# Fetching 59 row tiles with SyncE instead of GpSimd, with ScalarE starting the streaming transfers, in a two-layer graph network

**Profile.** How to read it: one execution, slowest core, us unless ns; L and a number is a source line. 1 busy time by engine, 2 the same in 40 slices (tenths; PEclk the granted TensorE clock), 3 DMA queues, 4 the chain that set the end, 5 groups by cost and what they waited for, 6 DMA issues and landing times. The chain is left out here.

```text
span 4321.3 us, 26539 instructions
## 1 busy us (share of the span) xinstructions
PE 2265.6 (52%) x6940; PEld 1200.3 (28%) x6940; DVE 2703.3 (63%) x4176; ACT 1719.3 (40%) x1950; POOL 3205.1 (74%) x3383
## 2 busy tenths in 40 slices
PE   4766876777777776666623333333333333333345
PEld 2433433443433443344611111111111111111124
DVE  6545454455454544444537787777877778777896
ACT  2222222222222222222215565555655556555572
POOL 5777777777777777777667777777777777777775
PEclk7676566566666556655556566666666666666666
DMA  5454454454454445454124444444444444444452
GB/s 183 153 168 154 153 163 158 153 168 154 153 167 154 153 152 170 153 160 122 55 72 138 165 166 156 149 154 165 166 156 144 159 166 163 156 140 165 159 176 84
DMA packets 180246, 653.36 MB, mean 151 GB/s; under 512 B 62544, under 2 KB 62924, under 8 KB 165503
## 3 DMA queue, kind: packets, MB, share of 16 engines
q1 hardware_dynamic: 71377, 485.49, 31.4%
q0 software_dynamic: 107968, 165.26, 14.9%
q10 hardware_dynamic: 750, 0.91, 0.1%
HBM read 379.26 MB, written 272.16 MB: 151 GB/s over the span
## 5 line engine op out<-in xcount | busy, mean ns | idle before, releaser
L409 POOL DMA_INDIRECT h_src<-h_tab,sources x1612 | 1528.5, 948 | 518.9 <-issue 480.0
L937 POOL DMA_INDIRECT fetched<-tab,sources x1612 | 1523.5, 945 | 491.2 <-issue 491.2
L1214 PE MATMUL zb_ps<-fetched,ident 128*128 128x496 f32 (+7 forms) x440 | 408.1, 1019 | 1061.9 <-DMA fetched<-tab,sources 1061.9
L438 PE MATMUL hw<-w_twice,soft 128*128 128x128 f32 x1612 | 528.9, 427 | 589.1 <-DVE msg L594 589.0
L572 DVE TENSOR_SCALAR zc<-z,b1h 128x512 f32<-128x512 f32 x248 | 161.4, 651 | 856.4 <-PE z L423 854.8
L438 PEld LDWEIGHTS hw<-w_twice,soft 128*128 128x128 f32 x1612 | 384.7, 295 | 956.2 <-issue 931.5
L481 ACT ACTIVATE lg<-zc 128x512 f32<-128x512 f32 x248 | 136.5, 550 | 1246.5 <-DVE zc L572 1245.7
L1087 DVE TENSOR_TENSOR_SCAN units<-mask,zb_ps 128x512 f32<-128x512 f32 (+7 forms) x220 | 255.4, 1161 | 440.9 <-PE zb_ps L1214 425.1
L440 PE MATMUL hw<-w_twice,edge 128*128 128x128 f32 x1612 | 471.2, 392 | 0.0
L973 ACT ACTIVATE wt<-wt 128x496 f32<-128x496 f32 (+7 forms) x220 | 130.9, 595 | 801.5 <-DVE wt L1090 800.8
L1210 PE MATMUL zb_ps<-units,ident 128*128 128x496 f32 (+7 forms) x440 | 309.8, 797 | 245.2 <-DVE pw_ps L1091 239.2
(11 more groups left out here) (214 smaller groups left out, 3358.4 us busy)
## 6 DMA issues: line engine op xcount, KB each, us to landing
rbf<-in_rbf_t SPq DMA_DIRECT2D x62, 1664.0 KB, 9.5
s<-rows SPq DMA_DIRECT2D x48, 1984.0 KB, 7.0
edge<-in_ef_t SPq DMA_DIRECT2D x62, 832.0 KB
v<-zeros SPq DMA_DIRECT2D x62, 832.0 KB
s<-rows SPq DMA_DIRECT2D x62, 832.0 KB, 4.5
vin<-v SPq DMA_DIRECT2D x48, 992.0 KB, 5.0
maxima<-max_rows SPq DMA_DIRECT2D x48, 992.0 KB, 4.5
h_src<-h_tab,sources POOLq DMA_INDIRECT x1612
```

The source lines that it names most:

```text
L409: nc.gpsimd.indirect_dma_start(g[k % 2][:, t, :], None, d.h1_tab, bass.IndirectOffsetOnAxis(m.sources[:, edge_at:edge_at + 1], 0)).then_in ...
L438: nc.tensor.matmul(out[:, at:at + P], soft[k % 2][:, col:col + P], m.w2_twice[:, :], start=(r == 0), stop=False, skip_group_check=True)
L937: nc.gpsimd.indirect_dma_start(g[k % G2][:, t, :], None, d.tab2, bass.IndirectOffsetOnAxis(m.sources[:, edge_at:edge_at + 1], 0)).then_inc ...
L1214: nc.tensor.matmul(out[:, :, 1:], m.ident[:, :], g[k % G2][:, 0:SIZES2[k], c].rearrange("p t c -> p c t"), start=False, stop=True, skip_gr ...
```

**Starting point.**

| | before |
|---|---|
| time, median of 3 | 4322.94 us (4322.81 to 4323.14) |
| profiled execution | 4323.15 us, span 4321.3 us |
| POOL (GpSimd) busy | 3205.1 us, 74% |
| DVE (VectorE) busy | 2703.3 us, 63% |
| PE (TensorE) busy | 2265.6 us, 52% |
| ACT (ScalarE) busy | 1719.3 us, 40% |
| DMA | 653.36 MB, mean 151 GB/s |

**Reference program.**

```python
# layer 0: message passing
h = softplus_b05(rbf @ W1 + b1) @ W2 + b2       # rbf: 206250 x 128
m = new_node[src] * h + (edge_f @ W3 + b3)      # edge_f: 206250 x 64
out = jax.ops.segment_sum(m, dst, num_segments=N)
# layer 1: attention by channel
ef = concatenate([features[src], features[dst]], axis=-1)
att = relu(ef @ W_lin.T + b_lin)
mx = segment_max(att, dst); ex = exp(att - mx[dst])
den = segment_sum(ex, dst); alpha = ex / den[dst]
new = segment_sum(alpha * ef, dst) @ W_out.T + b_out
```

**Change tried.** SyncE no longer starts the streaming transfers; ScalarE does, in its own order of work. SyncE instead fetches the last tile of every second full message chunk (30 tiles) and of three in five full softmax chunks (29 tiles), row by row, with 128 transfers per tile whose addresses it loads into registers, 32 at a time. GpSimd leaves these tiles out. The message chunks become 61 of 26 tiles and three of 12, 8 and 6. GpSimd issues its first 12 node gathers before the barrier into the node phase, and the first nine softmax gathers before the barrier out of it. In setup, SyncE stores the table before it loads W2 and W3, and the search table is loaded after the barrier. `b_out` goes through the last matmul as a row of ones instead of a VectorE addition.

```diff
+SIZES = [K] * 61 + [12, 8, 6]
+EARLY = SECTIONS[0][1]
+EARLY2 = 8
+ROWS_AT_ONCE = 32
+FETCHED1 = [k for k in range(CHUNKS) if k % 2 and SIZES[k] == K]
+FETCHED2 = [k for k in range(CHUNKS2) if k % 5 in (1, 2, 4) and SIZES2[k] == K2]
...
+def fetch_rows(nc, sp, at, row, table, tile, landed):
+    size = tile.shape[1] * 4
+    by_byte = table.bitcast(mybir.dt.uint8).rearrange("n c -> (n c)").unsqueeze(0)
+    for p0 in range(0, P, ROWS_AT_ONCE):
+        _, starts = nc.values_load_multi_w_load_instructions(
+            at[row:row + 1, p0:p0 + ROWS_AT_ONCE], engines=[mybir.EngineType.SP], min_val=0, max_val=(NODES_PAD - 1) * size,
...
+        for p, start in enumerate(starts, p0):
+            sp.dma_start(tile[p:p + 1, :].bitcast(mybir.dt.uint8), by_byte[:, bass.ds(start, size)]).then_inc(landed, 16)
...
@@ sum_phase, SyncE
+            sp.wait_ge(s.row_at_ready, 2)
+            for i, k in enumerate(FETCHED1):
                 if k >= 2:
...
+                    sp.wait_ge(s.msg_ready, GROUP_AT[k - 1])
+                fetch_rows(nc, sp, m.row_at1, i, d.h1_tab, g[k % 2][:, SIZES[k] - 1, :], s.fetched1_in[k % 2])
@@ sum_phase, GpSimd
-                for t in range(SIZES[k]):
+                for t in range(SIZES[k] - (k in FETCHED1)):
...
+            pool.wait_ge(s.indices_ready, 1)
+            pool.wait_ge(s.rows1_stored, 16 * CHUNKS)
+            for b in range(EARLY):
+                nc.gpsimd.indirect_dma_start(m.agg_early[:, b, :], None, d.s1,
+                                             bass.IndirectOffsetOnAxis(m.last_i[:, b:b + 1], 0)).then_inc(s.agg_in[0], 16)
@@ sum_phase, ScalarE
+            def after_scan(k):
+                to_rows(k)
+                store(k)
+                if k + 2 < CHUNKS:
+                    load_edge(k + 2)
+                zero_v(k)
...
+                if n == STEP_AT[k + 1] - 1 and k + 2 < CHUNKS:
+                    load_rbf(k + 2)
@@ sum_phase, VectorE
+                if k in FETCHED1 and n + 1 == STEP_AT[k + 1]:
+                    dve.wait_ge(s.fetched1_in[k % 2], 16 * P * len([j for j in FETCHED1 if j <= k and j % 2 == k % 2]))
@@ node_phase, GpSimd
+            pool.wait_ge(s.tab_stored, 16 * len(SECTIONS))
...
+            for t in range(EARLY2):
+                nc.gpsimd.indirect_dma_start(fetched[:, t, :], None, d.tab2,
+                                             bass.IndirectOffsetOnAxis(m.sources[:, t:t + 1], 0)).then_inc(s.gather2_in[0], 16)
             pool.wait_ge(s.v_stored, 16 * NB)
@@ softmax_phase, SyncE
+            for i, k in enumerate(FETCHED2):
+                if k >= G2:
+                    sp.wait_ge(s.q_ready, BLOCKS * (k - G2 + 1))
+                fetch_rows(nc, sp, m.row_at2, i, d.tab2, g[k % G2][:, K2 - 1, :], s.fetched2_in[k % G2])
@@ softmax_phase, GpSimd
-                for t in range(SIZES2[k]):
+                for t in range(0 if k else EARLY2, SIZES2[k] - (k in FETCHED2)):
```

More of the change, by code:

```diff
@@ L29 @@
 K = 26
-CHUNKS = 62
-T = K * CHUNKS
+SIZES = [K] * 61 + [12, 8, 6]
+CHUNKS = len(SIZES)
+T = sum(SIZES)
 EDGES_PAD = P * T
@@ L36 @@
 ZGROUPS = -(-(K // 2) // GROUP)
-SIZES = [K] * CHUNKS
 STARTS = [sum(SIZES[:k]) for k in range(CHUNKS + 1)]
@@ L118, in tiles_arrived @@
     k, z, _ = STEPS[n]
-    return sum(2 * c for j, y, c in STEPS if y == z and j <= k and j % 2 == k % 2)
+    by_row = [j for j in FETCHED1 if j <= k and j % 2 == k % 2 and STEPS[STEP_AT[j + 1] - 1][1] == z]
+    return sum(2 * c for j, y, c in STEPS if y == z and j <= k and j % 2 == k % 2) - len(by_row)
+def fetch_rows(nc, sp, at, row, table, tile, landed):
[4 more added lines that the diff above has]
+            at[row:row + 1, p0:p0 + ROWS_AT_ONCE], engines=[mybir.EngineType.SP], min_val=0, max_val=(NODES_PAD - 1) * size,
+            skip_runtime_bounds_check_because="an index of an edge is below the number of nodes")
+        for p, start in enumerate(starts, p0):
+            sp.dma_start(tile[p:p + 1, :].bitcast(mybir.dt.uint8), by_byte[:, bass.ds(start, size)]).then_inc(landed, 16)
 def over_channels(ap, n=C):
@@ L168, in _ @@
             sp.dma_start(m.early.dst_i[:, :], d.dst_ext).then_inc(s.dst_in, 16)
-            table = d.dst_rows.rearrange("(p c) w -> p c w", c=RC)
-            sp.dma_start(m.early.table_i[:, 1:, :], table).then_inc(s.table_in, 16)
-            sp.dma_start(m.early.table_i[1:RP, 0, :], table[0:RP - 1, RC - 1, :]).then_inc(s.table_in, 16)
+            h1_rows = d.h1_tab.rearrange("(p b) c -> p b c", b=NB)
+            for n, (b0, b1) in enumerate(SETUP_SECTIONS):
+                sp.wait_ge(s.h1_ready, n + 1)
+                sp.dma_start(h1_rows[:, b0:b1, :], h1[:, b0:b1, :]).then_inc(s.h1_stored, 16)
             sp.wait_ge(s.w23_zero, 2)
@@ L178, in _ @@
                 sp.dma_start(m.w3_twice[half, half], d.W3).then_inc(s.w23_in, 16)
[L180 to L183, removed]
             sp.wait_ge(s.h1_stored, 16 * len(SETUP_SECTIONS))
@@ L198, in _ @@
             act.dma_start(m.sources[:, :], d.src_rows).then_inc(s.sources_in, 16)
+            act.dma_start(m.row_at1[:, :], d.src_fetched1).then_inc(s.row_at_in, 16)
+            act.dma_start(m.row_at2[:, :], d.src_fetched2).then_inc(s.row_at_in, 16)
             for h in range(2):
@@ L220, in _ @@
             nc.vector.memset(m.w3_twice[:, :], 0.0).then_inc(s.w23_zero, 1)
-            ch.step(nc.vector.memset(m.early.table_i[0:1, 0, :], 0))
+            nc.vector.memset(m.early.table_i[0:1, 0, :], 0).then_inc(s.table_zero, 1)
             def centre(n):
@@ L268, in prepare @@
     ch.then_wait(nc.vector.tensor_tensor(m.link[:, :], m.link[:, :], m.same[:, 0:1], ALU.mult))
+    dve.wait_ge(s.row_at_in, 32)
+    for at, size in ((m.row_at1, 4 * C), (m.row_at2, 8 * C)):
+        nc.vector.tensor_scalar(at[:, :], at[:, :], float(size), None, ALU.mult).then_inc(s.row_at_ready, 1)
     dve.wait_ge(s.w_in, 80)
@@ L366, in _ @@
         def _(sp):
-            def load_rbf(k):
-                if k >= 2:
[L369 to L397, removed]
+            table = d.dst_rows.rearrange("(p c) w -> p c w", c=RC)
+            sp.wait_ge(s.table_zero, 1)
+            sp.dma_start(m.early.table_i[:, 1:, :], table).then_inc(s.table_in, 16)
+            sp.dma_start(m.early.table_i[1:RP, 0, :], table[0:RP - 1, RC - 1, :]).then_inc(s.table_in, 16)
+            sp.wait_ge(s.row_at_ready, 2)
+            for i, k in enumerate(FETCHED1):
+                if k >= 2:
+                    sp.wait_ge(s.msg_ready, GROUP_AT[k - 1])
+                fetch_rows(nc, sp, m.row_at1, i, d.h1_tab, g[k % 2][:, SIZES[k] - 1, :], s.fetched1_in[k % 2])
             sp.wait_ge(s.rows1_stored, 16 * CHUNKS)
@@ L477, in _, with load_rbf, load_edge, zero_v @@
         def _(act):
+            def load_rbf(k):
+                if k >= 2:
+                    act.wait_ge(s.z_ready, STEP_AT[k - 1])
+                act.dma_start(rbf[k % 2][:, 0:SIZES[k] * P], d.rbf_t[:, STARTS[k] * P:STARTS[k + 1] * P]).then_inc(s.rbf_in[k % 2], 16)
+            def load_edge(k):
+                if k >= 2:
+                    act.wait_ge(s.hw_ready, GROUP_AT[k - 1])
+                act.dma_start(edge[k % 2][:, 0:SIZES[k] // 2 * P],
+                              d.ef_t[:, STARTS[k] // 2 * P:STARTS[k + 1] // 2 * P]).then_inc(s.ef_in[k % 2], 16)
+            def zero_v(k):
+                half = SIZES[k] // 2 * C
+                act.dma_start(v_rows[:, STARTS[k] * C:STARTS[k + 1] * C].rearrange("p (j n) -> p j n", n=half),
+                              zeros[:, 0:half].unsqueeze(1).to_broadcast([P, 2, half])).then_inc(s.v_zeroed, 16)
+            def store(k):
+                act.wait_ge(s.rows1_ready, k + 1)
+                act.dma_start(s1_rows[:, STARTS[k]:STARTS[k + 1], :], rows[:, 0:SIZES[k], :]).then_inc(s.rows1_stored, 16)
+            def after_scan(k):
[4 more added lines that the diff above has]
+                zero_v(k)
             def softplus(n):
@@ L505, in node_starts @@
                 act.dma_start(m.start[:, :], d.cnt_tab[0:NODES_PAD, :].rearrange("(p b) o -> p (b o)", b=NB)).then_inc(s.start_in, 16)
+            for k in range(2):
+                load_rbf(k)
+                load_edge(k)
             nc.scalar.preload_act_table_set("natural_log_exp_and_others")
@@ L513, in _ @@
                     spread_mask(k)
+                if n == STEP_AT[k + 1] - 1 and k + 2 < CHUNKS:
+                    load_rbf(k + 2)
                 if n >= LAG and n - LAG == STEP_AT[STEPS[n - LAG][0] + 1] - 1:
-                    to_rows(STEPS[n - LAG][0])
+                    after_scan(STEPS[n - LAG][0])
                 if n == SEARCH_AT[-1] + 12:
@@ L519, in _ @@
                 if n == STEP_AT[STEPS[n][0] + 1] - 1:
-                    to_rows(STEPS[n][0])
+                    after_scan(STEPS[n][0])
         @block.vector
@@ L566, in node_indices @@
                 ch.then_wait(nc.vector.tensor_copy(m.start_i[:, :], m.tmp[:, :]))
+                dve.sem_inc(s.indices_ready, 1)
             def clamp(n):
@@ L635, in _, with node_phase @@
```

(92 more changed lines are left out.)

**After the run.** Change in run time: -1.9%.

| | before | after |
|---|---|---|
| time, median of 4 runs each, same chip | 4322.88 us | 4242.47 us (4241.78 to 4243.01) |
| ratio, 95% interval | | 0.9814 (0.9803 to 0.9826) |
| profiled execution's span | 4321.3 us | 4239.8 us |
| POOL busy | 3205.1 us | 3145.5 us |
| ACT busy | 1719.3 us | 1723.3 us |

The account below looks back on a forecast made before the run. GpSimd's gathers were taken to bound both streaming stages, about 2010 us twice out of 4321. Gains of 74 + 7 + 9 = 90 us, a few given back for slower landings, gave 4234 us, range 4205 to 4310.

Parts of the forecast that it names:

- 59 x 1.25 = 74 us come off a queue: GpSimd's queue in both streaming stages: 30 and 29 tiles fewer, 1.25 us per gather, 74 us saved.
- 128 rows cost SyncE 61 us: SyncE's row fetch per tile: 128 x 0.48 = 61 us, just fitting if address loads hide or are small.
- the streaming transfers cost nothing on ScalarE: Streaming transfers moved to ScalarE: a few issues per chunk on an engine 40% busy, priced at nothing on the path.
- 7 us come off the gap before the node gathers: GpSimd between last message gather and first node gather: short last chunks and early gathers take 7 of 14.8 us.
- 9 us come off the gap before the softmax gathers: GpSimd between its last scatter and second-stage gathers: gathers ahead of the barrier help take 9 of 10.3 us.
- a few us go to slower landings: Deduction from the summed 90 us gain: a few us given back for slower landings, leaving 4234 us.

**Why the prediction was right.**

The main cause: both long stages run at the pace of GpSimd's gathers, and the change makes its queue 59 gathers of 1.25 us shorter without slowing any that stay. The kernel went from 4322.9 to 4242.5 us. GpSimd's stretch of message gathers became 37.6 us shorter, against 30 x 1.25 = 37.5 by count. The stretch from its last scatter to its last softmax gather became 39.9 us shorter, against 29 x 1.25 = 36.3; it holds a barrier, of which more below. With SyncE's fetch alone taken out again, the kernel gave back 73 of the 80 us (ratio to the kernel before 0.9983, 0.9973 to 0.9992).

The Trainium skill, Perfetto Trace Analysis, "DMA Optimizations", says that where descriptor generation is the limit, spreading transfers over the engines that can issue them may help. The trace agrees: gathers stayed at 948 and 944 ns, and the time went down with their number.

Point by point:

- That 59 x 1.25 = 74 us come off a queue that bounds both stages: right, 73 us.
- That 128 rows cost SyncE 61 us and just fit into the 63 us that GpSimd leaves for a tile: right in the sum, 59.6 and 57.8 us, but by luck, for the parts are others. The forecast took 0.48 us per row from one issue in the trace before and no time for addresses. Rows followed each other at 0.33 us where none was held up, 42 us for 128; four loads of 32 addresses took about 2.2 us each, 9 us in all; slower rows and loads made up the remaining 7 to 9 us. The row that was priced too high paid for the loads that were not priced. That it only just fits was right: with nine tiles more in the softmax stage SyncE needed 56.7 us per tile, had 47 us, and the kernel took 4583 us, some 330 more.
- That the streaming transfers cost nothing on ScalarE: right as far as shown; with everything but the fetch in place the kernel was still 0.17% below the kernel before, and GpSimd waited 9.5 us in total for messages where it had waited 11.0. ScalarE's busy time (1719 to 1723 us) says nothing here, as it doesn't count the issuing of transfers. No run moved the transfers alone.
- That 7 us come off the gap before the node gathers: the gap did shrink by 6.6 us, from 14.8 to 8.2. The short chunks did it: with a last chunk of 26 tiles it was 14.4 us. But a new gap of 6.3 us opened between the early node gathers and the rest, and the node gathers and scatters with it became 5.3 us longer. Net, 1.3 us.
- That 9 us come off the gap before the softmax gathers: mis-sized. GpSimd still idles 8.7 us at that barrier, behind nine gathers instead of ahead of them; it was 10.3 us. The gap is 1.6 us shorter. The error was to take gathers issued ahead of a barrier for work that fills its idle time. GpSimd itself is the engine that the barrier waits for: its DRAIN, which every engine runs before it goes through a barrier, ended 7.8 us behind the last early gather, and the last of the other engines had ended its own 26.6 us before. Gathers put ahead of the barrier only make GpSimd arrive later. With both groups of early gathers put back behind the barriers, the kernel took 0.9816 of the time before, against 0.9814.
- That a few us go to slower landings: the forecast's own terms, 74 + 7 + 9 = 90 us, leave 4233, so 4234 gives back only one; the gathers that stayed took as long as before, and what their landings cost was not measured.
- Not priced: the first gather starts 2.95 us earlier, because SyncE reached the barrier out of setup at 25.9 instead of 29.1 us. Setup's transfers were reordered; the last store of the table was issued no earlier (22.9 against 22.6 us), so which part of the new order did it stays open. And one softmax gather that took 3.45 us in the trace before has no such neighbour after (the longest is 0.99 us).

The misses are 5.7 + 7.4 = 13.1 us too much at the barriers, less the 2.95 and 2.5 us that were not priced: 7.6 of the 8.5 us by which 4234 fell short of 4242.5. That errors of opposite sign took 5.5 of the 13.1 us back is luck.

What stays open: what GpSimd's DRAIN waits for. Behind the early gathers it ended 5.4 and 7.8 us after the last of them. With the early gathers put back it took 4.4 us at the barrier into the node phase, although GpSimd had been idle for 7.7 us. A barrier without it was not tried.

**What to carry to other kernels.**

When one engine's issue queue bounds a long stretch, count the instructions that leave it and multiply by its pace; then check that the engine which takes them over fits into the same period, because past that point the gain turns into a loss at once (73 us gained at 59 tiles, some 330 lost with nine more). Before you put work ahead of a barrier, look which engine arrives last: here it was the engine that got the work, and 21 gathers of 1.25 us moved ahead of two barriers gained 1 to 3 us. Price the ends of a stage by what must happen after its last input lands, and shorten that: a last chunk of 6 tiles instead of 26 cut GpSimd's idle time behind the message stage from 14.4 to 8.2 us.

**What the runs showed of the hardware.**

The load of 32 addresses into SyncE's registers took 2.18 us in the median, 236 times, about 9 us of each tile's 58 to 60; the shortest took 2.03 us. The Trainium skill, DMA: Bandwidth & Descriptors, "Latency and other measured facts", gives about 0.6 us as the floor of a `tensor_load`, without saying for how many registers; no load of 32 here came near it.

The issue of a one-row transfer took 0.23 us in the median on SyncE, and the next followed at 0.33 us; a single one, the first of all, took 13.0 us, and none in the softmax stage over 1.24 us.

At the two barriers around the node phase GpSimd's DRAIN took 4.4 to 23.7 us and ended 5.4 us or more behind the last gather or scatter that GpSimd had issued. SyncE's took 0.007 us.
